# Seed rows, one-hot layout and stage order in a two-layer AdaLN, GRU and mixture-of-experts kernel

## What was changed

Six things are changed.

- The biases are split in three bf16 parts once and stand as eight more rows in a `gseed` tensor of its own; the one-hot matrices pick them too. The bias matmuls over a quarter's input gates and over the new gate are gone.
- The first four quarters of input gates go to four banks of their own, are split by ScalarE and VectorE instead of GpSimd, and are handed out by two DMA queues. The bias rows are copied over all steps by VectorE. In a step, the waits for the next quarter stand ahead of the update gate's matmuls.
- In the router, gate and up is cut in three, with transposes and the positions between them; places are computed ahead of the inner product; the down projection comes last in the chunk. The 112 and 64 inner rows are each padded with zero rows, so that both halves of the down projection contract 128 rows.
- The counts of earlier chunks are summed by TensorE from `sel`, not by VectorE.
- The one-hot tensors are laid out in two halves of 4 slots, not one of 8.
- In the experts stage, the down projection of the last expert stands ahead of the transposes of the next one, and ScalarE and VectorE copy the turned rows later in their period.

```diff
+                sp.dma_start(brow[:], io["b_rows"]).then_inc(ldb, 16)
...
+                sp.dma_start(gseed[96:P, 0:QW], bpart[:]).then_inc(ldc, 16)
...
-                sp.wait_ge(split_lo, KC)
-                for j in range(AHEAD - 1):
-                    hand_out(j, j % 2, j // KC, j % KC)
+                for j in range(KC):
+                    sp.wait_ge(first_parts, j + 1)
+                    sp.dma_start(gseed[B * j:B * j + B, 0:TC * QW], parts[j][:, 0, :]).then_inc(seeds_first, 16)
+                sp.wait_ge(seeds_first, 16 * KC)
+                sp.wait_ge(seeds_more, 16 * 2 * KC)
+                for i in range(2):
+                    sp.sem_inc(seeds_ld[i], 48 * KC // 2)
+                hand_out(KC, 0, 1, 0)
...
-                def bias_unit(into, slot, first):
-                    nc.tensor.matmul(into[:, 0:QW], onesb[:], bias_row[:, bass.ds(slot * QW, QW)], start=first, stop=False)
-
...
-
-                def seed_n(at):
-                    seed(NB, 2, pick_in, at)
-                    nc.tensor.matmul(NB[:, 0:P], pick_hn[:].rearrange("p j c -> p (j c)"), bpart[:], start=False, stop=False)
...
+                    if s == 0:
+                        pe.wait_ge(xc_ready, i + 1)
+                        pe.wait_ge(q_kept, i + AHEAD)
                     if s == QS - 1:
                         pe.wait_ge(seeds_ld[0], (i + KC) // 2 * 48 + 48)
                         pe.wait_ge(seeds_ld[1], (i + KC + 1) // 2 * 48)
+                    recur(ZB, z_done, 1, [(whi, h_hi, False), (wlo, h_hi, False), (whi, h_lo_wide, False)], t)
                     pe.wait_ge(rT_done, t + 1)
                     seed(R, 0, pick, at)
                     pe.wait_ge(nT_done, t + 1)
-                    seed_n(at)
-                    if s == 0:
-                        pe.wait_ge(xc_ready, i + 1)
-                        pe.wait_ge(q_kept, i + AHEAD)
-                        bias_unit(G[0], slot, True)
-                    input_unit(G[0], xc, slot, s, False)
+                    seed(NB, 2, pick_in, at)
+                    input_unit(G[0], xc, slot, s, s == 0)
                     pe.wait_ge(zT_done, t + 1)
                     seed(ZB, 1, pick, at)
...
+                    if quarter == len(G):
+                        pe.wait_ge(first_rest, 1)
                     for k in range(QS):
-                        if k == KC - 1:
-                            pe.wait_ge(ldc, 16 * 6)
-                            bias_unit(G[quarter % 2], (quarter - AHEAD) % KC, False)
-                        input_unit(G[quarter % 2], xc0 if quarter < KC else xc, (quarter - AHEAD) % KC, k, k == 0)
-                pe.wait_ge(c_done, 19)
+                        input_unit(G[quarter % len(G)], xc0 if quarter < KC else xc, (quarter - AHEAD) % KC, k, k == 0)
...
+                def main(j):
+                    act.wait_ge(unit_done, j * QS + QS)
+                    nc.scalar.copy(parts[j][:, 0, :], G[j][:, 0:QW]).then_inc(first_hi, 1)
+
+                def middle(j):
+                    act.wait_ge(first_rest, j + 1)
+                    nc.scalar.copy(parts[j][:, 1, :], rest0[j % 2][:]).then_inc(first_mid, 1)
...
+                split_state(0)
+                split_state(1)
+                split_state(2)
+                main(0)
+                middle(0)
+                main(1)
+                middle(1)
+                split_state(3)
+                main(2)
+                middle(2)
+                main(3)
+                middle(3)
+                act.sem_inc(q_kept, KC)
...
+                bstep(nc.vector.memset(bpart[:], 0.0))
+                dve.wait_ge(ldb, 16)
+                bstep(nc.vector.tensor_copy(bpart[:, 0, :], brow[:]))
+                bstep(nc.vector.tensor_tensor(bmid[:], brow[:], bpart[:, 0, :], ALU.subtract))
+                bstep(nc.vector.tensor_copy(bpart[:, 1, :], bmid[:]))
+                bstep(nc.vector.tensor_tensor(bmid[:], bmid[:], bpart[:, 1, :], ALU.subtract))
+                bstep(nc.vector.tensor_copy(bpart[:, 2, :], bmid[:]))
...
+                nc.vector.tensor_tensor(pick_f[:], by_group, for_input, ALU.add).then_inc(c_done, 1)
+                dve.wait_ge(c_done, 11)
+                nc.vector.tensor_tensor(pick[:, :, 0:B], pick_f[:], for_state, ALU.add).then_inc(c_done, 1)
+                by_step = pick_in[:].rearrange("p j (b s) -> p s j b", s=4)
+                nc.vector.tensor_copy(by_step[:, 2], pick_f[:]).then_inc(c_done, 1)
+                nc.vector.tensor_copy(by_step[:, 1], for_state).then_inc(c_done, 1)
...
+                def rest_of(j):
+                    dve.wait_ge(first_hi, j + 1)
+                    if j >= 2:
+                        dve.wait_ge(first_parts, j - 1)
+                    nc.vector.tensor_tensor(rest0[j % 2][:], G[j][:, 0:QW], parts[j][:, 0, :], ALU.subtract).then_inc(first_rest, 1)
+
+                def last_of(j):
+                    dve.wait_ge(first_mid, j + 1)
+                    nc.vector.tensor_tensor(parts[j][:, 2, :], rest0[j % 2][:], parts[j][:, 1, :], ALU.subtract
+                                            ).then_inc(first_parts, 1)
+
+                split_state(0)
+                dve.wait_ge(ldc, 16)
+                nc.vector.tensor_copy(gseed[96:P, QW:].rearrange("p (t f) -> p t f", f=QW),
+                                      gseed[96:P, 0:QW].unsqueeze(1).broadcast_to([32, 2 * TC - 1, QW])).then_inc(c_done, 1)
+                split_state(1)
+                rest_of(0)
+                last_of(0)
+                split_state(2)
+                rest_of(1)
+                last_of(1)
+                split_state(3)
+                for j in range(2, KC):
+                    rest_of(j)
+                    last_of(j)
...
+                for j in range(KC):
+                    pool.wait_ge(first_parts, j + 1)
+                    for x in range(1, 3):
+                        at = 32 * x + B * j
+                        nc.gpsimd.dma_start(gseed[at:at + B, 0:TC * QW], parts[j][:, x, :]).then_inc(seeds_more, 16)
+                pool.sem_inc(part_step, 3 * KC)
+                pool.sem_inc(parts_ready, KC)
+                for a in range(4):
+                    split_gates(KC, 0, a, KC // 2)
...
+        oh_high = [sb(f"oh_high{r}", [P, TOPK // OG, P, OG], F16) for r in range(CT)]
+        oh_tok = [sb(f"oh_tok{r}", [P, TOPK // OG, P, OG], F16) for r in range(CT)]
+        oh_low = [sb(f"oh_low{r}", [P, TOPK // OG, P, OG], F16) for r in range(CT)]
...
+                        pe.wait_ge(place_ready, c)
...
+                def gate_up(c, a):
+                    if a == 0:
+                        pe.wait_ge(hT_hi, c + 1)
...
+                    for k in range(KC):
+                        for i, j in PARTS:
...
                     pe.wait_ge(sel_ready, c + 1)
-                    if c:
-                        pe.wait_ge(place_ready, c)
-                    pe.wait_ge(counted, c + 1)
                     nc.tensor.matmul(per_tile(PS), before[:], sel[c][:], start=True, stop=False)
-                    nc.tensor.matmul(per_tile(PS), onesb[:], each_tile(count[c][:]), start=False, stop=False)
+                    for a in range(c):
+                        for t in range(CT):
+                            nc.tensor.matmul(per_tile(PS), onesb[:], each_tile(sel[a][:, t, :]), start=False, stop=False)
...
-                        n = CUT[a].stop - CUT[a].start
                         for h, j in PARTS:
-                            last = nc.tensor.matmul(DN[t % 2][:], ahT[h][0:n, a, t * P:(t + 1) * P], shd_part[j][0:n, a, :],
+                            last = nc.tensor.matmul(DN[t % 2][:], ahT[h][:, a, t * P:(t + 1) * P], shd_part[j][:, a, :],
...
-                    pe.wait_ge(place_ready, c + 1)
+                    if c:
+                        pe.wait_ge(tab_kept, c)
...
-                            last = nc.tensor.matmul(TB, oh_low[t][:, :, a], oh_tok[t][:, :, a],
+                            last = nc.tensor.matmul(TB, oh_low[t][:, a // OG, :, a % OG], oh_tok[t][:, a // OG, :, a % OG],
...
                 for c in range(NC):
+                    gate_up(c, 0)
+                    turn_rows(c, 0)
+                    gate_up(c, 1)
+                    turn_rows(c, 1)
+                    positions(c)
+                    gate_up(c, 2)
+                    turn_rows(c, 2)
                     if c:
                         put(c - 1)
                     if c + 1 < NC:
                         logits(c + 1)
-                    positions(c)
+                    turn_rows(c, 3)
+                    if c == 0:
+                        pe.wait_ge(dn_hi, 1)
+                        pe.wait_ge(dn_lo, 1)
+                    pe.wait_ge(a_ready, c + 1)
                     for t in range(CT):
-                        turn_rows(c, t)
-                        if t == 0:
-                            pe.wait_ge(a_ready, c + 1)
                         down(c, t)
-                    if c + 1 < NC:
-                        gate_up(c + 1)
```

(51 more changed lines are left out.)

## The program it belongs to

```python
# x: 8 x 256 x 512 (2048 tokens), cond_2048: 8 x 512 (first state)
x = x + ffn0(attention0(x, cond_2048))
def cell(h, x):                       # scanned over 256 steps, serial
    gi = x @ W_ih + b_ih
    gh = h @ W_hh + b_hh
    i_r, i_z, i_n = split(gi, 3); h_r, h_z, h_n = split(gh, 3)
    r = sigmoid(i_r + h_r); z = sigmoid(i_z + h_z)
    n = tanh(i_n + r * h_n)
    return (1 - z) * n + z * h
hs = scan(cell, cond_2048, x)         # 2048 rows of 512
# E = 64 experts, inner width I = 176, K = 8, each expert reads up to 256 rows here
scores = sigmoid(hs @ router_weight.T); sc = scores + e_bias
# best 4 of 8 groups by their two best sc, then the best 8 experts of those groups
topk_w = 2.5 * scores[topk_idx] / sum(scores[topk_idx])
pos = rows of the same expert ahead of this one (token order)
buf[e, pos] = hs[token]
y = (silu(buf @ w_gate) * (buf @ w_up)) @ w_down
moe[token] += y[e, pos] * topk_w
out = x + moe + (silu(hs @ sh_gate) * (hs @ sh_up)) @ sh_down
```

## Baseline

| what | value |
|---|---|
| median of three runs | 2339.52 us (2333.06 to 2351.09) |
| profiled execution, its own time | 2336.33 us |
| its span | 2334.4 us |
| TensorE busy, matmul | 2068.6 us (89%) |
| VectorE busy | 1342.0 us (57%) |
| ScalarE busy | 821.5 us (35%) |
| GpSimd busy | 767.9 us (33%) |
| DMA, mean over the span | 82 GB/s |

### One profiled run, no edit

How to read it: one execution, slowest core, us unless ns; L and a number is a source line. 1 busy time by engine, 2 the same in 40 slices (tenths; PEclk the granted TensorE clock), 3 DMA queues, 4 the chain that set the end, 5 groups by cost and what they waited for, 6 DMA issues and landing times. The chain is left out here.

```text
span 2334.4 us, 99860 instructions
## 1 busy us (share of the span) xinstructions
PE 2068.6 (89%) x42482; PEld 1372.7 (59%) x42501; DVE 1342.0 (57%) x3280; ACT 821.5 (35%) x1691; POOL 767.9 (33%) x995
## 2 busy tenths in 40 slices
PE   3998888988759999999999999979879898889986
PEld 2544444444327777777777777745456566556654
DVE  3345556555546666666666666674535656566563
ACT  1222323213212222222222222233245556666553
POOL 0000000000032333333333333322146766776674
PEclk9799999999869999999999999976579999999997
DMA  6000000001021111111111111131159999999996
GB/s 242 33 1 0 0 0 0 0 0 38 17 27 21 20 25 21 25 23 23 23 22 24 22 24 21 25 111 52 49 162 224 243 221 243 238 234 243 228 238 125
DMA packets 95972, 191.95 MB, mean 82 GB/s; under 512 B 14320, under 2 KB 41352, under 8 KB 95928
## 3 DMA queue, kind: packets, MB, share of 16 engines
q1 hardware_dynamic: 64856, 116.64, 19.8%
q0 software_dynamic: 28672, 71.32, 14.6%
q10 hardware_dynamic: 2400, 3.42, 0.4%
HBM read 127.39 MB, written 43.58 MB: 73 GB/s over the span
## 5 line engine op out<-in xcount | busy, mean ns | idle before, releaser
L848 PE MATMUL bank<-whi,hx 128*8 128x128 bf16 (+1 forms) x20480 | 483.4, 222 | 12.3 <-issue 8.2
L848 PEld LDWEIGHTS bank<-whi,hx 128*8 128x8 bf16 (+1 forms) x20480 | 361.0, 114 | 116.7 <-DVE hx L986 113.7
L848 PE MATMUL bank<-wlo,hx 128*8 128x128 bf16 (+1 forms) x12288 | 308.9, 219 | 0.6 <-issue 0.6
L1619 POOL DMA_INDIRECT out_rows<-y,slot_tok x128 | 236.4, 1847 | 166.9 <-DMA out_rows<-y,slot_tok 77.9
L1660 PE MATMUL bank<-xgT,wgu_hi 128*112 128x256 bf16 (+1 forms) x1536 | 275.1, 281 | 2.2 <-DVE xgT L1779 2.2
L827 PE MATMUL bank<-w_in,xc 128*128 (+1 forms) x528 | 231.7, 522 | 6.2 <-ACT gq L906 6.2
L999 POOL COPY xT<-hx 128x32 f32 x256 | 61.9, 242 | 531.1 <-DVE hx L986 531.1
L848 PEld LDWEIGHTS bank<-wlo,hx 128*8 128x8 bf16 (+1 forms) x12288 | 214.0, 95 | 0.7 <-issue 0.7
L1660 PE MATMUL bank<-xgT,wgu_lo 128*112 128x256 bf16 (+1 forms) x768 | 214.2, 279 | 0.0
L919 ACT ACTIVATE dr<-rT 128x32 f32<-128x32 f32 x256 | 67.8, 265 | 398.1 <-DVE rT L971 398.1
L971 DVE STREAM_TRANSPOSE rT<-bank 128x128 f32<-128x128 f32 x256 | 81.2, 317 | 219.3 <-PE bank L848 219.3
(11 more groups left out here) (286 smaller groups left out, 3886.5 us busy)
## 6 DMA issues: line engine op xcount, KB each, us to landing
wgu<-in_w_gate_up SPq DMA_DIRECT2D x64, 704.0 KB, 4.6
whh<-parts SPq DMA_DIRECT2D x207, 96.0 KB
wdn<-in_w_down SPq DMA_DIRECT2D x64, 224.0 KB, 4.3
wdn<-in_w_down SPq DMA_DIRECT2D x64, 128.0 KB, 5.1
x<-in_x SPq DMA_DIRECT2D x4, 1024.0 KB, 20.9
hs_rows<-rows SPq DMA_DIRECT2D x16, 256.0 KB, 2.3
out_rows<-x SPq DMA_DIRECT2D x16, 256.0 KB, 2.0
w_in<-in_W_qkv SPq DMA_DIRECT2D x1, 3072.0 KB, 26.0
```

The source lines that it names most:

```text
L848: last = nc.tensor.matmul(into[32 * j:32 * j + rows, 0:P], hk, part[:, k, at:at + P], start=False, stop=(a + 1 == len(passes) and k == KC ...
L1619: nc.gpsimd.indirect_dma_start(self.out, bass.IndirectOffsetOnAxis(slot_tok[:, u:u + 1].bitcast(U32), 0), y[e % 2][h][:], None, compute_op ...
```

## Expected

The time was taken as 653 us attention layer, 42 us GRU opening, 256 serial GRU steps, about 190 us router and 620 us experts. 2340 - 15 - 11 - 35 - 5 = 2274 us, range 2235 to 2308.

## On the chip

The edit saved 3.5% of the run time.

The changed kernel takes 2255.56 us (median of four runs, 2245.35 to 2257.28), the kernel before 2336.29 us on the same chip (median of four). The ratio is 0.9645, 95% interval 0.9593 to 0.9696: 81 us less. The profiled execution took 2245.35 us, with a span of 2243.2 us where the one before had 2334.4 us. It is the fastest run of the changed kernel, so the profiles differ by 91 us where the medians differ by 81 us.

What follows compares the result with a forecast made beforehand.

Steps and rivals of the forecast that it cites:

- GRU steps: In the 256 serial GRU steps: dropping the wide bias matmul returns about 0.24 us in 64 steps, 15 us less.
- GRU opening: At the GRU's start: direct seed parts over two queues remove two TensorE waits but add a VectorE copy, 11 us less.
- router: In the router's four chunks: earlier places, smaller stride, even contractions and more full clock, less added count matmuls, 35 us less.
- experts: In the experts stage: TensorE's new order hides the gather wait but leaves the row-adding DMA chain, 5 us less.
- the stop: In each router chunk: places ahead of the gate remove most of TensorE's 3.57 us wait for the inner rest, minus 12.
- the stride: In the router's one-hot weight loads: halving the stride may take 2 us per chunk, minus 8.
- the padding: In the router's down projection: even 128-row contractions give about minus 3.
- the clock: In the router: with shorter low-use stretches more work runs at full clock instead of 0.5 to 0.7, minus 17.
- more count matmuls: In the router: 20 more count matmuls net cost 5 us.
- The waits moved ahead of the update gate's matmuls: In the GRU steps: they may take back some of the gain or shorten the loop edge, plus or minus 8.
- two waits: In the GRU opening: TensorE's waits of 4.66 us for bias rows and 6.24 us for ScalarE's copy are removed.
- the serial chain of row-adding DMAs: In the experts stage: 73.1% row-adding DMAs and 22.1% their issue, each waiting for the last, with DMA engines about 95% busy.

## Review

### Why the prediction was right, and where it was not

The forecast was 2274 us from 2340 us, from four terms: GRU steps -15, GRU opening -11, router -35, experts -5. The kernel took 2255.56 us, inside the range of 2235 to 2308 us. Direction and the order of the terms were right; the router's term was too small by a third, and its make-up was wrong.

**The main cause is TensorE's clock in the router.** Between the two profiles the router (first logits matmul to slot table) fell from 174.0 to 121.3 us. TensorE's busy time fell by 48.7 us, its idle time by 4.0 us. Of the busy time, 14.7 us are the one-hot matmuls themselves (30.5 to 15.8 us); the other 34.0 us are the remaining matmuls, of which there are more than before, at a granted clock of 0.87 instead of 0.63. What shows the cause is a run with more work: with the one-hot layout alone changed the router took 150.1 us, and with 64 matmuls added on top, placed in the stop ahead of the down projection, it took 120.5 us, at a clock of 0.92 instead of 0.71. Nothing was taken away in it but the stop. With the two together the router is as fast as in the changed kernel, without the padding and in the old order. The new order of the router was not tried alone.

**The clock was lost in two places and held down in a third, and the change mends each.**

- The one-hot matmuls read elements 16 bytes apart, each weight load took 0.23 us, and in the second to fourth chunk the granted clock fell 3.8 to 5.1 us after their start. Changed back alone, the layout takes the router from 121.3 to 142.7 us; put alone into the kernel before, from 174.0 to 150.1 us. At a stride of 8 bytes a weight load takes 0.12 us.
- TensorE stopped for 3.6 to 4.5 us in each chunk ahead of the down projection, until VectorE had the low part of the inner activations. Behind this stop it ran at half clock. In the kernel before, the stop is what lost the clock in the first chunk only, as the one-hot matmuls had lost it in the others; with the layout mended it lost it in all four. With places computed ahead of the gate, and gate and up cut in three, 0.6 us of 15.2 us of these stops are left.
- The down projection of 112 and 64 rows, entered at half clock, stayed there for 13.7 us without a wait. Padded to 128 rows alone, in the kernel before, it came back to full clock after 2.7 to 5.1 us, and the router fell to 146.7 us. In the changed kernel it is entered at full clock in three chunks of four, and without the padding the router takes 122.3 us against 121.3 us.

These gains do not add: the layout and the filled stop together give 53.5 us, the whole gain of the router; padding by itself gives 27.3 us in the kernel before, and in the changed kernel 5.0 us of TensorE's busy time, of which 1 us shows in the router's time. The layout is worth nearly the same in both kernels, 23.9 us in the one before and 21.4 us in the changed one.

**The step that failed is the sizing of the router's term.** It gave 12 us to the stop, 8 us to the stride, 3 us to the padding and 17 us to the clock, and took back 5 us for more count matmuls. Measured: the stops ahead of the down projection shrank by 14.6 us, but idle time fell by 4.0 us only, since other waits came in (5.4 us for ScalarE's row copies, 2.9 us for VectorE in the first chunk, and 3.9 us instead of 1.8 us ahead of the last one-hot matmuls); the stride gave 14.7 us; the clock 34 us, net of the count matmuls added; and the padding, booked at 3 us as even 128-row contractions, is by itself one of the ways to the clock. Why the clock should give 17 us the forecast did not work out from any row.

**GRU steps: mechanism right, term 4 us small.** Dropping the 384-column bias matmul took the interval behind it from 3.32 to 3.08 us, 15.6 us over the loop, where 15 us were forecast. With this matmul, the narrow one and the old place of the waits put back together, the loop took 818.6 us, against 805.5 us changed and 824.8 us before. The narrow matmul costs nothing, since the vector tail covers it. The forecast took all other steps for 3.07 us; every fourth, at the loop edge, took 3.29 us. The waits moved ahead of the update gate's matmuls, given as plus or minus 8, go with 7.7 us less at the loop edge and 4.1 us more in the interval before it; they were not moved alone. Of the 15.6 us only 9.4 came back with a stand-in matmul; why the rest did not is open.

**GRU opening: the size came out, partly by luck.** 9.6 us less against 11. The forecast removed two waits, 4.7 us for the bias rows and 6.2 us for ScalarE's copy, and both are gone. But it left out the wait for the seeds' DMAs, which stood behind them and grew from 8.5 to 14.7 us. So TensorE's idle time gave 4.6 us (20.7 to 16.1 us); the other 5.0 us are its busy time (28.1 to 23.1 us), where the bias matmuls are gone and the granted clock is 0.74 instead of 0.68. What each of these two is worth was not separated.

**Experts: the size is not refuted, the reason is weaker than it was put.** The forecast gave TensorE's new order 5 us only, since the serial chain of row-adding DMAs stays. That chain was read from 40 us, with shares that add up to 110%. The chain of waits of the kernel before over the whole stage is this:

```profile
by line: DMA out_rows<-y,slot_tok 47.2%; POOL out_rows L1619 16.9%; issue 11.4%; DMA xg<-hs_rows,slot_tok 7.0%; PE bank L1660 6.2%; PE bank L1675 6.1%; PE bank L1644 1.7%; ACT y L1731 0.8%; POOL xg L1608 0.6%; DVE xgT L1779 0.2%; POOLq L161
```

TensorE (bank) has 14% of it and the gathers (xg) 7%, beside 47.2% for the row-adding DMAs. The stage went from 625.7 to 622.1 us between the profiles, but the new order put alone into the kernel before makes it 0.59% faster (interval 0.26 to 0.92%), about 14 us, with the clock in this stage at 0.97 instead of 0.94. Over ten profiles the stage took 618.2 to 629.1 us with the new order and 624.5 to 650.1 us with the old one. Undoing it in the changed kernel did not show a loss in the kernel's time, so its worth there stays open between 0 and some 14 us.

The 6 us of the profiles' difference that no term has lie in the first layer, which is the same code and ends between 644.6 and 655.9 us over the profiles.

### What to carry to other kernels

Where a stage has TensorE busy and the granted clock well under full, ask first which instruction the clock was lost at and how long it took to come back, and price everything behind it at the two clocks; a stop of 4 us cost some 30 us over four chunks here. A stop that can't be removed can be filled, and a thin contraction behind a stop can be padded. Two mends for the same loss do not add, so try each alone in the old kernel and each undone in the new.

Read strides of operands in TensorE's slow groups: halving a stride from 16 to 8 bytes halved the time of 32 weight loads, 7.33 to 3.69 us (both operands stride alike, and they were not tried one by one). The Trainium skill (SBUF — State Buffer, Specifications (TRN2)) says that SBUF is read in lines of 16 bytes and that at least two reads must hit a line for full bandwidth; this case's trace agrees, with 0.23 us a weight load at one f16 element per 16 bytes and 0.12 us at two. And read a chain over the whole stage, not over one stretch of it.

### What the runs showed of the hardware

- Matmuls of 512 columns that follow each other without a wait do not always bring the clock back. Nine times in three kernels a down projection with 112 and 64 contracted rows, in groups of three with short gaps between, began at half clock, and it stayed at half to its end: for 13.7 us with transposes between the parts, for 11.2 us without. Nine times in three kernels one padded to 128 rows began at half clock, and it rose after 2.1 to 5.1 us. The same 112- and 64-row work kept full clock when it began at full clock. The Trainium skill (TensorE: Matmul & The Clock Gate, What's actually happening) says that the half rate is the default and that activity releases it; the trace agrees for the gate and up behind it, where the clock rose after 2.4 to 5.2 us, and not for those 13.7 us of matmuls, which did not release it. Whether the rows or the gaps of some 0.15 us between the groups decide was not separated; the padding removes both.
- Thin work loses the clock though TensorE never waits: in the changed kernel with the old layout, 32 one-hot matmuls at 0.23 us each took the granted clock from 1.00 to 0.50, and the logits behind them took 6.90 us instead of 3.70 us.
- Added work can save time: 64 matmuls more, 30 us less.
